# Attention's step: the queries' projection ahead of the first outputs, and the values turned by DMA transposes of their two fp16 parts

## The chip, the cores and the metric

One core of a Trainium2 chip runs the whole kernel. The metric is the device time of one execution in microseconds (us).

## What is computed

The input is x of shape (1, 2048, 256). Four blocks follow each other, each with a layer norm ahead and a residual add behind: attention a, a mixture of experts (ffn), attention b, and the same mixture of experts again. The change touches attention a alone:

```python
def _mxfp4_matmul(x, codes, scales, block_size=32):
    w = codes * jnp.repeat(scales, block_size, axis=0)
    return x @ w

q = _mxfp4_matmul(x, wq_codes, wq_scales) + bq      # k, v alike
# 16 heads of 128, S = 2048
scores = jnp.einsum('bqhd,bkhd->bhqk', q, k) / jnp.sqrt(jnp.float32(HEAD_DIM))
attn = jax.nn.softmax(scores, axis=-1)
out = jnp.einsum('bhqk,bkhd->bqhd', attn, v).reshape(B, S, NUM_HEADS * HEAD_DIM)
return _mxfp4_matmul(out, wo_codes, wo_scales) + bo

x = x + _L0_attn_a_ref(_layernorm(x, axis=-1), ...)
```

## The kernel before

Attention a runs over 16 heads with 4 blocks of 512 queries each: 64 steps, numbered n, each a head hh and a block b. A step has four tiles t of 128 queries. Numbers of fp32 size are held as two fp16 parts, "hi" (the rounded value) and "lo" (the rest), and a product is three matmuls: hi by hi, hi by lo, lo by hi.

In a step, for each tile: TensorE makes the scores against 2048 keys in two halves (`score`, L462; the banks a_scores_front, two of them in turn, and the single a_scores_back). VectorE takes the maximum of each half (`maximum`, L720) and negates it (`negate`, L724). ScalarE takes the exponentials from the banks (`exponentials`, L625) and rounds them to the hi part (`exps_hi`, L637). The lo part is made by GpSimd for tiles 0 and 1 and by VectorE for tiles 2 and 3 (that of tile 3 in the next step). SyncE turns both parts by DMA transposes of 128x2048 (`turn`, L372), so that keys lie on the partitions. The product of exponentials and values (`values`, L475) lies in three pieces: the first 14 matmuls at the end of the next step (`first_values`), 18 and 16 more in the step after that (`values(1, ...)`, `last_values`), all into the bank a_out. Then `out_hi` and `out_lo` split the result, `outputs` (L484) multiplies it by wo, two tiles at a time and again in the bank a_out, and VectorE adds each pair to the residual (`add_first`, `add_second`, L754, L760), of which `add_first` frees the bank for the second pair (ya_added).

Each step also makes one block of 512 of the keys, of the values and of the queries to come, all in one bank, a_proj (`mbank`, L281), by `project` (L449, six matmuls of 512 columns). `value_block` (L318) says which block of values. The projections give features on the partitions, which is right for keys and queries. The values must lie with keys on the partitions: ScalarE stores the projection in fp32 in a_values_by_feature (`store_values`, L603), TensorE turns it by four fp32 transposes against the identity back into a_proj (`turn_values`, L457), and ScalarE and VectorE split that into values_hi and values_lo (L608, L695).

No planner sets the order: each engine runs its own `step` in the order written (TensorE L515, ScalarE L652, VectorE L774, GpSimd L432, SyncE L376) and waits on semaphores that count. `run` (L328) unrolls the first and the last pair of heads and loops over the six between; SyncE's steps are all unrolled. SyncE starts a step when `pv_done` says that the turned tiles of two steps before have been used.

Of the kernel before, what the change touches and what calls it, by code (L numbers as in the profile page):

```python
# [17 lines left out]
FP32 = mybir.dt.float32  # L18
# [30 lines left out]
class Shared:  # L49
# [176 lines left out]
def attention_stage(nc, S, x_in, ident_in, wqkv_codes, wqkv_scales, wo_codes, wo_scales, bo):  # L226
# [13 lines left out]
    with ExitStack() as ctx:  # L240
# [7 lines left out]
        Ql = [sb(f"queries_lo{i}", [P, TB], FP16) for i in range(2)]  # L248
        vft = sb("values_by_feature", [P, TB], FP32)
        both = sb("exponentials", [P, 2 * TOK], FP32)  # L250
# [36 lines left out]

        exps_ready, e_hi, v_stored = sem("exps_ready"), sem("e_hi"), sem("v_stored")
        v_hi, q_hi, k_hi, o_hi = sem("v_hi"), sem("q_hi"), sem("k_hi"), sem("o_hi")
# [57 lines left out]
        def _(sp):  # L347
# [24 lines left out]
            def turn(T, part, q, t):  # L372

                return sp.dma_start_transpose(T[q][:, :, t * P:(t + 1) * P], part[t % 2][:, :])

            def step(n, pair, m):  # L376
                hh, b, qq = at(m)

                since(sp, pv_done, n - 1)
                for t in range(TPB):  # L380
                    sp.wait_ge(e_hi, n * TPB + (t + 1))
                    turn(Th, Eh, qq, t).then_inc(turned_hi[t], 16)
                    if t < 2:
                        sp.wait_ge(e_lo_pool, n * 2 + (t + 1))
                    else:
                        sp.wait_ge(e_lo_dve, n * 2 + (t - 1))
                    turn(Tl, El, qq, t).then_inc(turned_lo[t], 16)
                    h = pair * 2 + hh
                    if b == 0 and t == 1 and h + 1 < NH:
                        sp.wait_ge(wo_split, h + 1)  # L390
                        load_o(h + 1)
                    if b == 0 and t == 2 and h + 2 < NH:
                        sp.wait_ge(w_split, h + 2)
                        load_qkv(h + 2)
# [53 lines left out]
        def _(pe):  # L448
# [7 lines left out]

            def turn_values(bank=mbank):  # L457
                for i in range(TPB):
                    mm = pe.transpose(bank[:, i * P:(i + 1) * P], vft[:, i * P:(i + 1) * P], S.ident[:, :])
                mm.then_inc(v_turned, 1)  # L460

            def score(n, t, half, hh, qq):  # L462
# [44 lines left out]

            def first_values(n, hv, qv):

                since(pe, yb_added, n - 1)  # L510
                for t in range(TPB):
                    pe.wait_ge(turned_hi[t], n * 16)
                values(0, hv, qv)

            def step(n, pair, m, first, last):  # L515
# [15 lines left out]
                if first and m == 1:  # L531
                    pe.wait_ge(v_stored, 3)
                    turn_values(obank)
# [22 lines left out]
                if first and m == 0:  # L556
                    pe.wait_ge(v_stored, 2)
                    turn_values(obank)
# [14 lines left out]
                if first and m == 0:  # L573
                    pe.wait_ge(v_lo, 2)
                    project(V, 0, 1, v_made, obank)
                if has_first:
                    first_values(n, h1, q1)

# [23 lines left out]
        def _(act):  # L602
            def store_values(i, count, bank=mbank):  # L603

                act.wait_ge(v_made, count)
                act.activation(vft[:, :], bank[:, :], ACT.Identity, bias=bias[i][:, V:V + 1]).then_inc(v_stored, 1)

            def values_hi(i, b, count, bank=mbank):  # L608
                act.wait_ge(v_turned, count)
                act.activation(Vh[i][:, b * TPB:(b + 1) * TPB, :].rearrange("p t d -> p (t d)"), bank[:, :],  # L610
                               ACT.Copy).then_inc(v_hi, 1)

# [39 lines left out]
            def step(n, pair, m, first, last):  # L652
# [4 lines left out]
                exponentials(n, 0, qq)  # L657
                if first and m == 1:
                    values_hi(0, 1, 3, obank)
                if makes_values:  # L660
                    store_values(iv, blocks_made(n))
                exps_hi(n, 0)

                if makes_values:
                    values_hi(iv, bv, blocks_made(n))
                exponentials(n, 1, qq)
# [3 lines left out]
                if first and m == 0:  # L670
                    store_values(0, 2, obank)

# [3 lines left out]
                exps_hi(n, 2)  # L676
                if first and m == 0:
                    values_hi(0, 0, 2, obank)

                if not last:  # L680
# [3 lines left out]
                if first and m == 0:  # L684
                    store_values(0, 3, obank)

# [7 lines left out]
        def _(dve):  # L694
            def values_lo(i, b, count, bank=mbank):  # L695
                tiles = lambda v: v[i][:, b * TPB:(b + 1) * TPB, :].rearrange("p t d -> p (t d)")
# [77 lines left out]
            def step(n, pair, m, first, last):  # L774
# [8 lines left out]
                if first and m == 1:  # L783
                    values_lo(0, 1, 3, obank)
                if has_first:
# [5 lines left out]
                if not (last and b >= 2):  # L791
                    values_lo(iv, bv, blocks_made(n))
                if has_rest:
# [5 lines left out]
                if has_rest:  # L799
                    add_first(n, b2)  # L800
                    add_second(n, b2)
                if not (last and b == NB - 1):
                    queries_lo(hq, qn, n + 2)

                maximum(n, 3, 0)
                maximum(n, 3, 1)
                negate(n, 3)
                if first and m == 0:
                    values_lo(0, 0, 2, obank)
                if not last:  # L810
# [1217 lines left out]
```

## Time and profile before

| what | us |
|---|---|
| median of 3 runs (2869.67 to 2879.72) | 2878.86 |
| the profiled execution | 2879.03 |
| its span, from the first to the last instruction | 2877.2 |
| TensorE busy (matmuls), of that span | 2723.5 |
| VectorE busy | 2041.0 |
| ScalarE busy | 1623.8 |
| GpSimd busy | 1252.4 |

The mean granted clock of TensorE is 0.976 of full speed. Attention a fills the span to about 1790 us. PE is TensorE's matmuls, PEld its weight loads, DVE VectorE, ACT ScalarE, POOL GpSimd, SP SyncE, whose entries in the timeline are the issuing of DMAs. The ends of matmuls are modelled: a matmul of 512 columns is shown with 0.38 us, while the next one starts 0.22 us after it, so starts say what TensorE spends. "Idle before" names the engine whose work ended the wait.

### The profile page before, as it was taken

To read this page: it belongs to the slowest core of one execution; us is meant where nothing else is said; L and a number is where in the kernel's file an instruction comes from. 1 tells how busy PE (TensorE), PEld (TensorE's weight loads), DVE (VectorE), ACT (ScalarE), POOL (GpSimd) and SP (SyncE) were. 2 spreads that over 40 slices of the span, in tenths; PEclk is the share of its full clock that TensorE was granted. 3 is DMA by queue.
4 is the path that set the end of the run, shared out by engine and by line. 5 is a ranking of instruction groups with operands and counts; after the bars stand their busy time and mean duration, and the time that the engine had idled before them with its cause. 6 is when DMAs were issued, how large, how long until landed. Compare 5 with 4: busy or idle time off the path is not lost. (4 is left out here: it accounts for less than half of the span.)

```text
span 2877.2 us, 39331 instructions
## 1 busy us (share of the span) xinstructions
PE 2723.5 (95%) x14112; PEld 1718.4 (60%) x14112; DVE 2041.0 (71%) x2696; ACT 1623.8 (56%) x2193; POOL 1252.4 (44%) x918
## 2 busy tenths in 40 slices
PE   5999999999999999999999998999999785999999
PEld 2444444444444444444444444788888675798888
DVE  6777777777777777776776775986666566996665
ACT  5767767776777677776777775532222343432222
POOL 3433433433433434434434332376555242386554
PEclk9999999999999999999999999999999876999999
DMA  4999889989899898898998997152322111162332
GB/s 124 161 163 171 164 164 159 168 164 163 165 171 155 165 179 145 167 177 147 171 175 152 160 161 142 50 134 72 90 80 55 45 30 45 45 150 66 80 92 72
DMA packets 1099053, 369.74 MB, mean 129 GB/s; under 512 B 1069552, under 2 KB 1081200, under 8 KB 1092848
## 3 DMA queue, kind: packets, MB, share of 16 engines
q1 hardware_dynamic: 1098864, 367.34, 65.6%
q8 instruction: 103, 1.69, 0.2%
q14 instruction: 86, 0.70, 0.1%
HBM read 94.11 MB, written 4.72 MB: 34 GB/s over the span
## 5 line engine op out<-in xcount | busy, mean ns | idle before, releaser
L423 POOL TENSOR_TENSOR a_exponentials_lo<-a_exponentials,a_exponentials_hi 128x1024 f16<-128x1024 f32 x128 | 273.0, 2133 | 1038.7 <-ACT a_exponentials_hi L644 1038.7
L644 ACT ACTIVATE a_exponentials_hi<-a_exponentials 128x2048 f16<-128x2048 f32 x256 | 488.9, 1910 | 2.2
L634 ACT ACTIVATE a_exponentials<-a_scores_front,a_negmax 128x1024 f32<-128x1024 f32 x256 | 284.8, 1112 | 314.0 <-DVE a_negmax L727 314.0
L722 DVE TENSOR_REDUCE a_halfmax<-a_scores_front 128x1 f32<-128x1024 f32 x256 | 312.8, 1222 | 201.4 <-PE a_scores_front L471 201.3
L479 PE MATMUL a_out<-a_turned_hi,a_values_hi 128*128 128x512 f16 x1008 | 382.0, 379 | 0.0
L479 PE MATMUL a_out<-a_turned_hi,a_values_lo 128*128 128x512 f16 x1008 | 382.0, 379 | 0.0
L722 DVE TENSOR_REDUCE a_halfmax<-a_scores_back 128x1 f32<-128x1024 f32 x256 | 312.8, 1222 | 18.4 <-PE a_scores_back L471 5.9
L1059 POOL TENSOR_TENSOR mr_e_inner_lo<-mr_e_inner,mr_e_inner_hi 128x512 fp32r<-128x512 f32 x160 | 219.3, 1370 | 236.8 <-ACT mr_e_inner_hi L1289 236.8
L1119 PE MATMUL mr_banks<-normed_hi,mr_e_w_hi 128*128 128x512 f32 x768 | 303.8, 396 | 1.4 <-ACT mr_weights_by_expert L1278 1.4
L1119 PE MATMUL mr_banks<-normed_lo,mr_e_w_hi 128*128 128x512 f32 x768 | 302.2, 393 | 0.0
L1119 PE MATMUL mr_banks<-normed_hi,mr_e_w_lo 128*128 128x512 f32 x768 | 300.4, 391 | 0.0
L740 DVE TENSOR_TENSOR a_exponentials_lo<-a_exponentials,a_exponentials_hi 128x2048 f16<-128x2048 f32 x128 | 295.0, 2304 | 1.9 <-ACT a_exponentials_hi L644 1.9
L634 ACT ACTIVATE a_exponentials<-a_scores_back,a_negmax 128x1024 f32<-128x1024 f32 x256 | 283.2, 1106 | 0.0
L424 POOL TENSOR_TENSOR a_exponentials_lo<-a_exponentials,a_exponentials_hi 128x1024 f16<-128x1024 f32 x128 | 273.2, 2134 | 0.0
L1289 ACT ACTIVATE mr_e_inner_hi<-mr_e_inner 128x512 fp32r<-128x512 f32 x156 | 98.4, 631 | 299.7 <-DVE mr_e_inner L1449 282.6
L1443 DVE TENSOR_TENSOR mr_e_inner<-mr_e_silu,mr_banks 128x512 f32<-128x512 f32 x160 | 110.0, 687 | 207.4 <-PE mr_banks L1119 207.2
L479 PE MATMUL a_out<-a_turned_lo,a_values_hi 128*128 128x512 f16 x1008 | 227.8, 379 | 0.0
L471 PE MATMUL a_scores_front<-a_keys_hi,a_queries_hi 128*128 128x512 f16 x512 | 195.5, 382 | 10.5 <-issue 9.0
L471 PE MATMUL a_scores_back<-a_keys_hi,a_queries_hi 128*128 128x512 f16 x512 | 194.6, 380 | 10.6 <-ACT a_exponentials L634 10.6
L1438 DVE TENSOR_TENSOR residual<-residual,mr_banks 128x1024 f32<-128x1024 f32 x160 | 195.0, 1219 | 13.1 <-PE mr_banks L1156 13.1
L471 PE MATMUL a_scores_back<-a_keys_hi,a_queries_lo 128*128 128x512 f16 x512 | 194.8, 380 | 0.0
L471 PE MATMUL a_scores_back<-a_keys_lo,a_queries_hi 128*128 128x512 f16 x512 | 194.6, 380 | 0.0
(291 smaller groups left out, 5980.6 us busy)
## 6 DMA issues: line engine op xcount, KB each, us to landing
mr_weights_by_feature<-weights_by_expert SPq DMA_DIRECT2D x30, 768.0 KB, 6.9
mr_e_raw<-in_experts_w SPq DMA_DIRECT2D x48, 384.0 KB, 3.2
mr_weights_by_feature<-weights_by_expert SPq DMA_DIRECT2D x28, 512.0 KB, 7.3
mr_weights_by_feature<-weights_by_expert SPq DMA_DIRECT2D x38, 256.0 KB, 5.0
a_codes<-in_wqkv_codes SPq DMA_DIRECT2D x16, 385.5 KB, 4.2
a_scales<-in_wqkv_scales SPq DMA_DIRECT2D x16, 384.0 KB, 4.4
a_turned_hi<-a_exponentials_hi SPq DMA_TRANSPOSE x256, 4.7
a_turned_lo<-a_exponentials_lo SPq DMA_TRANSPOSE x256, 5.0
```

Of the source, the lines that this page charges most:

```text
L423: pool.tensor_tensor(El[t][:, 0:HALF], E[t][:, 0:HALF], Eh[t][:, 0:HALF], ALU.subtract)
L424: pool.tensor_tensor(El[t][:, HALF:], E[t][:, HALF:], Eh[t][:, HALF:], ALU.subtract).then_inc(e_lo_pool, 1)
L471: mm = pe.matmul(bank[:, c * TB:(c + 1) * TB], q[qq][:, t * P:(t + 1) * P], k[hh][:, cols], start=(q is Qh and k is Kh), stop=(q is Ql))
L479: mm = pe.matmul(bank, (Vh if v == "h" else Vl)[hv][:, kt, :], (Th if e == "hi" else Tl)[qv][:, kt, :], start=(i == 0), stop=(i == len(PV) ...
L634: act.activation(E[t % 2][:, keys], half_of(t, half), ACT.Exp, bias=negmax[:, t:t + 1], scale=SCALE, accum_out=rowsum[qq][:, t, half:half ...
L644: act.activation(Eh[t % 2][:, :], E[t % 2][:, :], ACT.Copy).then_inc(e_hi, 1)
L722: dve.tensor_reduce(halfmax[:, t, half:half + 1], half_of(t, half), AX.X, ALU.max).then_inc(half_ready, 1)
L740: dve.tensor_tensor(El[i][:, :], E[i][:, :], Eh[i][:, :], ALU.subtract).then_inc(e_lo_dve, 1)
L1059: pool.tensor_tensor(X.Hl[q][:, :], X.h[q][:, :], fp(X.Hh[q][:, :]), ALU.subtract).then_inc(X.inner_lo, 1)
L1119: mm = pe.matmul(bank, w[i][:, cols], x[:, c, block_of(b)], start=(c == 0 and k == 0), stop=(c == KC - 1 and k == 2))
L1438: dve.tensor_tensor(x, x, out_ps[q], ALU.add).then_inc(X.out_added, 1)
L1443: dve.tensor_tensor(X.h[q][:, :], X.a[q][:, :], up_ps[q], ALU.mult).then_inc(X.up_used, 1)
```

## The change

TensorE's `turn_values` and its fp32 tile are gone. ScalarE now rounds the projection of the values, with the bias, straight to an fp16 tile a_values_by_feature_hi, and VectorE subtracts that from the bank into a_values_by_feature_lo. SyncE turns each by a DMA transpose of 128x512 into values_hi and values_lo, in each step behind the transposes of tile 0 (in step 0 two more pairs, behind those of tiles 2 and 3). There is one such pair of tiles, so ScalarE waits until the pair of the block before has been turned. TensorE waits for v_turned ahead of `values(1, ...)` and, where b is 1, ahead of the first values. In TensorE's step the queries' projection moves ahead of the first outputs, and the front scores of tile 3 move between the first and the second outputs. In VectorE's step `queries_lo` and `add_second` move behind the front maximum of tile 3.

```diff
-        vft = sb("values_by_feature", [P, TB], FP32)
+        vfh, vfl = sb("values_by_feature_hi", [P, TB], FP16), sb("values_by_feature_lo", [P, TB], FP16)
...
+            def turn_values(i, b, count):
+                tiles = slice(b * TPB, (b + 1) * TPB)
+                sp.wait_ge(v_hi, count)
+                sp.dma_start_transpose(Vh[i][:, tiles, :], vfh[:, :]).then_inc(v_turned, 16)
+                sp.wait_ge(v_lo, count)
+                sp.dma_start_transpose(Vl[i][:, tiles, :], vfl[:, :]).then_inc(v_turned, 16)
...
                     turn(Tl, El, qq, t).then_inc(turned_lo[t], 16)
+                    if t == 0 and n < STEPS - 2:
+                        turn_values(*value_block(m), blocks_made(n))
+                    if n == 0 and t >= 2:
+                        turn_values(0, t - 2, t)
...
-            def turn_values(bank=mbank):
-                for i in range(TPB):
-                    mm = pe.transpose(bank[:, i * P:(i + 1) * P], vft[:, i * P:(i + 1) * P], S.ident[:, :])
-                mm.then_inc(v_turned, 1)
...
-            def first_values(n, hv, qv):
+            def first_values(n, hv, qv, count):
                 since(pe, yb_added, n - 1)
+                if count is not None:
+                    pe.wait_ge(v_turned, count)
...
                 if has_rest:
+                    pe.wait_ge(v_turned, 32 * NH * NB if last and b >= 2 else n * 32 + 64)
                     values(1, h2, q2)
 
                 score(n, 1, 0, hh, qq)
                 score(n, 1, 1, hh, qq)
-                if makes_values:
-                    pe.wait_ge(v_stored, blocks_made(n))
-                    turn_values()
...
                 score(n, 2, 0, hh, qq)
                 score(n, 2, 1, hh, qq)
+                if makes_values:
+                    pe.wait_ge(v_lo, blocks_made(n))
+                if makes_query:
+                    hq, bq, _ = at(m + 1)
+                    project(Q, hq, bq, q_made)
                 if has_rest:
                     pe.wait_ge(o_lo, n - 1)
                     if b == 2:
                         pe.wait_ge(wo_split, pair * 2 + (hh + 1))
                     outputs(obank, 0, h2, ya_made)
-                if makes_values:
-                    pe.wait_ge(v_lo, blocks_made(n))
...
-                if makes_query:
-                    hq, bq, _ = at(m + 1)
-                    project(Q, hq, bq, q_made)
+
+                score(n, 3, 0, hh, qq)
                 if has_rest:
                     pe.wait_ge(ya_added, n - 1)
                     outputs(obank, 2, h2, yb_made)
-
-                score(n, 3, 0, hh, qq)
                 score(n, 3, 1, hh, qq)
...
                 if has_first:
-                    first_values(n, h1, q1)
+                    first_values(n, h1, q1, n * 32 + 32 if b == 1 else None)
...
-            def store_values(i, count, bank=mbank):
+            def values_hi(i, count, bank=mbank):
                 act.wait_ge(v_made, count)
-                act.activation(vft[:, :], bank[:, :], ACT.Identity, bias=bias[i][:, V:V + 1]).then_inc(v_stored, 1)
-
-            def values_hi(i, b, count, bank=mbank):
-                act.wait_ge(v_turned, count)
-                act.activation(Vh[i][:, b * TPB:(b + 1) * TPB, :].rearrange("p t d -> p (t d)"), bank[:, :],
-                               ACT.Copy).then_inc(v_hi, 1)
+                since(act, v_turned, count * 32 - 32)
+                act.activation(vfh[:, :], bank[:, :], ACT.Identity, bias=bias[i][:, V:V + 1]).then_inc(v_hi, 1)
...
-                dve.tensor_tensor(tiles(Vl), bank[:, :], tiles(Vh), ALU.subtract).then_inc(v_lo, 1)
+                dve.scalar_tensor_tensor(out=vfl[:, :], in0=bank[:, :], scalar=bias[i][:, V:V + 1],
+                                         in1=vfh[:, :], op0=ALU.add, op1=ALU.subtract).then_inc(v_lo, 1)
...
                 if has_rest:
                     add_first(n, b2)
-                    add_second(n, b2)
+
+                maximum(n, 3, 0)
                 if not (last and b == NB - 1):
                     queries_lo(hq, qn, n + 2)
-
-                maximum(n, 3, 0)
+                if has_rest:
+                    add_second(n, b2)
                 maximum(n, 3, 1)
```

## Rows read from the trace of the kernel before

**Rows 1.** Steady stretch: busy us of each engine, granted clock, DMA share, GB/s

```profile
800.00:1000.00 200.00, 195.84 (x952) 95.56 (x951) 143.01 (x174) 141.76 (x183) 81.55 (x44) 1.00 0.92 165
```

**Rows 2.** Timeline of ScalarE: start, us, engine, line, operation, tiles, idle before and releaser

```profile
924.76 1.11 ACT L634 ACTIVATE a_exponentials<-a_scores_front,a_negmax 128x1024 f32<-128x1024 f32 x1 [1.70 <-DVE a_negmax L727]
...
926.95 0.68 ACT L619 ACTIVATE a_queries_hi<-a_proj,a_bias 128x512 f16<-128x512 f32 x1
...
981.13 0.68 ACT L619 ACTIVATE a_queries_hi<-a_proj,a_bias 128x512 f16<-128x512 f32 x1
...
987.57 1.91 ACT L644 ACTIVATE a_exponentials_hi<-a_exponentials 128x2048 f16<-128x2048 f32 x1
991.78 1.11 ACT L634 ACTIVATE a_exponentials<-a_scores_front,a_negmax 128x1024 f32<-128x1024 f32 x1 [2.30 <-DVE a_negmax L727]
```

**Rows 3.** Timeline of TensorE in one step

```profile
916.57 0.60 PE L459 MATMUL a_proj<-identity_sb,a_values_by_feature 128*128 128x128 f32 x4
917.01 3.62 PE L479 MATMUL a_out<-a_turned_lo,a_values_hi 128*128 128x512 f16 x16
...
922.84 0.38 PE L471 MATMUL a_scores_back<-a_keys_hi,a_queries_lo 128*128 128x512 f16 x1
...
923.76 0.39 PE L453 MATMUL a_proj<-a_normed_hi,a_wqkv_hi 128*128 128x512 f16 x1
...
924.85 0.38 PE L453 MATMUL a_proj<-a_normed_hi,a_wqkv_lo 128*128 128x512 f16 x1
925.56 0.39 PE L489 MATMUL a_out<-a_wo_hi,a_out_hi 128*128 128x256 f32 x1 [0.34 <-DVE residual L769]
...
926.38 0.39 PE L471 MATMUL a_scores_front<-a_keys_hi,a_queries_hi 128*128 128x512 f16 x1
...
928.98 0.38 PE L453 MATMUL a_proj<-a_normed_hi,a_wqkv_hi 128*128 128x512 f16 x1
```

**Rows 4.** Timeline of VectorE in the same step

```profile
921.29 0.69 DVE L712 TENSOR_TENSOR a_out_lo<-a_out,a_out_hi 128x512 fp32r<-128x512 f32 x1 [2.45 <-ACT a_out_hi L623]
...
924.51 0.21 DVE L727 TENSOR_SCALAR a_negmax<-a_halfmax 128x1 f32<-128x1 f32 x1
924.64 0.86 DVE L769 SCALAR_TENSOR_TENSOR residual<-a_out,a_rowsum_inverse,residual 128x256 f32<-128x256 f32 x2
...
927.67 0.75 DVE L707 SCALAR_TENSOR_TENSOR a_queries_lo<-a_proj,a_bias,a_queries_hi 128x512 f16<-128x512 f32 x1 [0.22 <-ACT a_queries_hi L619]
928.34 1.22 DVE L722 TENSOR_REDUCE a_halfmax<-a_scores_front 128x1 f32<-128x1024 f32 x1
929.47 1.22 DVE L722 TENSOR_REDUCE a_halfmax<-a_scores_back 128x1 f32<-128x1024 f32 x1
```

**Rows 5.** Groups of instructions of attention: count, busy us, mean ns, idle before

```profile
L459 PE MATMUL a_proj<-identity_sb,a_values_by_feature 128*128 128x128 f32 x248 | 37.7, 275 | 0.0
```

**Rows 6.** Slices of 1 us, columns as in rows 1

```profile
971.00:972.00 1.00, 1.00 (x8) 0.57 (x7) 1.00 (x1) 0.60 (x1) 1.00 (x2) 1.00 0.00 0
...
975.00:976.00 1.00, 1.00 (x7) 0.46 (x5) 0.53 (x1) 1.00 (x2) 0.00 (x0) 1.00 0.00 0
...
986.00:987.00 1.00, 1.00 (x6) 0.46 (x5) 1.00 (x2) 1.00 (x3) 1.00 (x2) 1.00 1.17 223
```

**Rows 7.** Timeline of SyncE's queue in the same step: start, us of issue

```profile
920.65 1.84 SPq L374 DMA_TRANSPOSE a_turned_hi<-a_exponentials_hi  x1
...
925.44 1.97 SPq L374 DMA_TRANSPOSE a_turned_hi<-a_exponentials_hi  x1
```

**Rows 8.** The page's DMA issues: count, KB each, median us to landing

```profile
a_codes<-in_wqkv_codes SPq DMA_DIRECT2D x16, 385.5 KB, 4.2
...
a_turned_hi<-a_exponentials_hi SPq DMA_TRANSPOSE x256, 4.7
```

**Rows 9.** Timeline of SyncE's queue in the first steps

```profile
71.16 1.74 SPq L374 DMA_TRANSPOSE a_turned_lo<-a_exponentials_lo  x1
```

**Rows 10.** Timeline of ScalarE in the first steps

```profile
73.74 1.11 ACT L634 ACTIVATE a_exponentials<-a_scores_front,a_negmax 128x1024 f32<-128x1024 f32 x1 [1.74 <-DVE a_negmax L727]
```

More of the change, by code:

```diff
@@ L286, in attention_stage @@
         ya_made, yb_made = sem("ya_made"), sem("yb_made")
-        exps_ready, e_hi, v_stored = sem("exps_ready"), sem("e_hi"), sem("v_stored")
+        exps_ready, e_hi = sem("exps_ready"), sem("e_hi")
         v_hi, q_hi, k_hi, o_hi = sem("v_hi"), sem("q_hi"), sem("k_hi"), sem("o_hi")
@@ L530, in step @@
                     project(V, iv, bv, v_made)
-                if first and m == 1:
-                    pe.wait_ge(v_stored, 3)
-                    turn_values(obank)
                 if has_rest:
+                    pe.wait_ge(v_turned, 32 * NH * NB if last and b >= 2 else n * 32 + 64)
                     values(1, h2, q2)
@@ L553, in step @@
                     outputs(obank, 0, h2, ya_made)
-                if makes_values:
-                    pe.wait_ge(v_lo, blocks_made(n))
-                if first and m == 0:
-                    pe.wait_ge(v_stored, 2)
-                    turn_values(obank)
-                if makes_query:
-                    hq, bq, _ = at(m + 1)
-                    project(Q, hq, bq, q_made)
+                score(n, 3, 0, hh, qq)
                 if has_rest:
@@ L575, in step @@
                     project(V, 0, 1, v_made, obank)
+                if first and m == 1:
+                    pe.wait_ge(v_lo, 3)
                 if has_first:
-                    first_values(n, h1, q1)
+                    first_values(n, h1, q1, n * 32 + 32 if b == 1 else None)
             run(pe, step)
@@ L657, in step @@
                 exponentials(n, 0, qq)
-                if first and m == 1:
-                    values_hi(0, 1, 3, obank)
                 if makes_values:
-                    store_values(iv, blocks_made(n))
+                    values_hi(iv, blocks_made(n))
                 exps_hi(n, 0)
-                if makes_values:
-                    values_hi(iv, bv, blocks_made(n))
                 exponentials(n, 1, qq)
@@ L670, in step @@
                 if first and m == 0:
-                    store_values(0, 2, obank)
+                    values_hi(0, 2, obank)
                 exponentials(n, 2, qq)
@@ L676, in step @@
                 exps_hi(n, 2)
-                if first and m == 0:
-                    values_hi(0, 0, 2, obank)
                 if not last:
@@ L684, in step @@
                 if first and m == 0:
-                    store_values(0, 3, obank)
+                    values_hi(0, 3, obank)
             run(act, step)
@@ L694, in _, with values_lo @@
         def _(dve):
-            def values_lo(i, b, count, bank=mbank):
-                tiles = lambda v: v[i][:, b * TPB:(b + 1) * TPB, :].rearrange("p t d -> p (t d)")
+            def values_lo(i, count, bank=mbank):
                 dve.wait_ge(v_hi, count)
-                dve.tensor_tensor(tiles(Vl), bank[:, :], tiles(Vh), ALU.subtract).then_inc(v_lo, 1)
+                dve.scalar_tensor_tensor(out=vfl[:, :], in0=bank[:, :], scalar=bias[i][:, V:V + 1],
+                                         in1=vfh[:, :], op0=ALU.add, op1=ALU.subtract).then_inc(v_lo, 1)
             def keys_lo(i, b, count, bank=mbank):
@@ L783, in step @@
                 if first and m == 1:
-                    values_lo(0, 1, 3, obank)
+                    values_lo(0, 3, obank)
                 if has_first:
@@ L791, in step @@
                 if not (last and b >= 2):
-                    values_lo(iv, bv, blocks_made(n))
+                    values_lo(iv, blocks_made(n))
                 if has_rest:
@@ L808, in step @@
                 if first and m == 0:
-                    values_lo(0, 0, 2, obank)
+                    values_lo(0, 2, obank)
                 if not last:
```

## The prediction, made before the changed kernel ran

> **What bounds the kernel now.** I read the busy time by stretches first. In a steady stretch of attention, 800 to 1000 us, TensorE is busy 195.8 of 200 us at a granted clock of 1.00, VectorE 143, ScalarE 142, and the DMA engines show a share of 0.92 [rows 1]. So a microsecond taken from TensorE's queue there is a microsecond of the kernel, unless another engine's chain is right behind. Then the timelines of one step, since attention is 64 near-identical steps (16 heads by 4 blocks): two starts of the queries' high part 54.18 us apart over two steps give a period of 27.09 us [rows 2]. In TensorE's timeline [rows 3] the matmuls follow each other without a hole, (922.84 - 917.01) / 27 = 0.216 us per 512-column fp16 matmul, and two things stand out: the four transposes of the values at 916.57, and one hole, 0.34 us idle before the second pair of outputs at 925.56, released by VectorE's residual add.
>
> **The change part by part.** The sum is made against the profiled execution (2879.03 us, span 2877.2), which lies 0.17 us above the median of 2878.86. I count from S, the moment when the scores of tile 2 are issued: 922.84 + 0.22 = 923.06.
>
> Removed transposes. The four begin at 916.57 and the following work begins at 917.01 [rows 3]: 0.44 us of TensorE per step. ScalarE's two passes over the values become one (0.60 us less), VectorE's subtraction gains a bias term (0.75 against 0.68 us, as queries_lo is of that form [rows 4]); both engines have idle time around them, so I cost both at nothing. All 62 steps with a values block lose the transposes, 60 of them in the steady part.
>
> The Trainium skill, page "TensorE: Matmul & The Clock Gate", section on the PE-mode transpose, gives about 275 ns for one 128x128 transpose in a kernel; the trace has the same 275 ns as the mean duration of one [rows 5]. By that figure the four would be worth 1.10 us, where the starts say 0.44.
>
> The hole before the second outputs. Outputs in flow take 923.76 - 923.06 = 0.70 us. The queries' projection ends at 924.85 + 0.22 = 925.07, so the scores of tile 3 could start at 925.77; they start at 926.38 [rows 3]. The wait costs 0.61 us, more than its recorded 0.34, since the restart is not overlapped. In the new order the projection (1.30 us) stands ahead of the first outputs: these are issued from S+1.30 to S+2.00, and their last result is there at S+2.16. VectorE's add_first starts then (it has been free since its negation at 924.51 + 0.21, S+1.66), takes 0.86, ends at S+3.06 [rows 4], and the second outputs could go at S+3.12 (0.06 from 925.50 to 925.56). Meanwhile TensorE has the front scores of tile 3 until S+3.30. The wait is covered, with 0.18 us to spare: gain 0.61 us.
>
> What is late next. TensorE's next wait is that for q_lo ahead of the keys' projection, as they share the bank a_proj. Before, queries_lo was over at 928.42 and the projection began at 928.98 [rows 3, 4]. Now TensorE arrives at S+2.00 + 1.30 + 0.70 + 1.30 = S+5.30. queries_lo is moved behind the front maximum of tile 3: that needs the front scores (S+3.46 with the last matmul's latency), runs S+3.50 to 4.63 (1.13 us, as 928.34 less the next start); queries_hi starts 2.19 us after the exponentials of tile 2, as at 926.95 against 924.76 [rows 2]. Those started at S+1.70; counted from S they come 0.08 later, at S+1.78, since VectorE's out_lo at 921.29 hangs on ScalarE and not on the TensorE time saved; so queries_hi ends at S+4.65, queries_lo at S+5.44, and TensorE starts at S+5.50. That is a new wait of 0.20 us. The keys' projection thus starts at S+5.50 where it was at 928.98 - 923.06 = S+5.92: 0.42 gained, and with the transposes 0.86 per step. Bounds for the new wait: nothing, if VectorE's pieces overlap as closely as its best neighbours, and 0.61, the size of the wait that it replaces. I take 0.20. Queued behind it are the first values of the previous step and the next step's scores, all of which shift together. add_second moves behind queries_lo, S+5.3 to 6.2, and the back maximum of tile 3 then ends at S+7.4 (930.7, S+7.6, before), so the exponentials of tile 3 are not later.
>
> The added DMAs. SyncE gets two transposes of 128x512 per step, between the low part of tile 0 and the high part of tile 1. Its waits there (v_hi, v_lo) are long fulfilled. 2 x 131 KB at the 223 GB/s of a full slice is 1.2 us; in the same step the DMA engines stand still in five slices in a row, 971 to 976 [rows 6]. Issue: a large one holds SyncE for 1.84 or 1.97 us [rows 7]; a small one lies between a quarter of that and all of it, and I take 0.9, as SyncE seems held by the transfers. The high part of tile 1, issued at 925.44, S+2.38, is then issued at S+4.2 and lands 4.7 us later [rows 8], S+8.9. Who needs it is exps_hi of tile 3: it stood 6.44 us after queries_hi (987.57 against 981.13 [rows 2]), S+10.3, and comes to S+10.0. So 1.1 us to spare, and ScalarE had another 2.30 us of idle time behind it at 991.78. TensorE's new waits on v_turned ahead of values(1) ask for transposes issued a step earlier, and ScalarE's, ahead of values_hi with exps_hi and the next exponentials behind it, for those of the step before too: nothing in the steady part. The wait for v_lo ahead of the queries' projection is fulfilled too, as values_lo stands two instructions ahead of the maximum of tile 2. Steps that also load weights have less room; the bound is in the rival below.
>
> The start. values_hi now also waits until the previous block's two transposes have landed, since there is one pair of staging tiles. In steps 0 and 1 three blocks come close together. The block of step 1 waits for that of block 1, which SyncE issues behind the low part of tile 3, itself issued at 71.16 [rows 9] and some 2.7 us earlier in the new order, as VectorE no longer waits there. I get 68.5 + 1.7 + 1.8 of issue and about 3 to land, 75.0; then values_hi 0.6 and exps_hi 1.9; the next exponentials start at 77.6 where they were at 73.74 [rows 10]. Cost 4 us, between -3 (only VectorE's earlier start counts) and 8 (both the waits of step 0 and step 1 in full).
>
> Sum: 60 steps x 0.86 = 51.6, two last steps x 0.6 = 1.2, start -4: 48.8 less. 2879.0 - 48.8 = 2830.2 us.
>
> **The rivals.**
> - A wait re-forms. The covers are 0.18 us for the outputs and below nothing for the keys. If VectorE's adds, or the queries' low part, come 0.4 us later than I place them, TensorE gives back what the reordering won and only the transposes are left: 60 x 0.44 - 4 = 22, 2857 us. For it: two tight meetings in one step. Chance 0.18.
> - No new wait and no cost at the start: 60 x 1.05 + 1.2 = 64, 2815 us. Chance 0.12.
> - The saved time all reappears as waiting because the exponentials' chain, which hangs on ScalarE and VectorE, sets the period: 2879 us. Against it: ScalarE's idle time before most exponentials, 2.30 us at 991.78 [rows 2]. Chance 0.05.
> - Slower: the transposes become the bound. If a small transpose costs the queue as much as a large one (524 KB at 223 GB/s, 2.35 us), a step needs 27.09 - 5.0 of standstill + 4.7 = 26.8 us, and the projections' weights, codes and scales of 385 KB each in one step of four [rows 8], take 3.5 us, 0.9 on average: 27.7 us, 0.6 above the period, 62 x 0.6 = 37, 2916 us. It would show as ScalarE waiting for turned_hi. It decides from 26.2 - 22.1 - 0.9 = 3.2 us for the pair on; by bytes it is 1.2. Chance 0.06.
> - A transpose holds TensorE for its whole recorded 275 ns: 4 x 0.275 = 1.10 in place of 0.44, another 41 us gained, 2789 us. The starts speak against it. Chance 0.01. This is what the page named above would give.
>
> **How the numbers follow.** The forecast has the remaining 0.58, with 2818 to 2845 around it. The range 2814 to 2858 takes in the first two rivals and the bounds of the new wait and of the start; it leaves out about 0.15. A difference of 0.5% (14.4 us) is about what a measurement of this kernel can tell from none. Faster by more than that: the forecast and the first two rivals and the last, less their tails, 0.86; within: 0.08; slower: 0.06.
>
> **What would show it.** The period between two queries_hi should be 26.2 us; 26.6 means that a wait re-formed, and the idle time before the outputs or before the a_proj matmuls in the groups of lines names it. Idle before L489 by the residual should be near zero, and a new idle time of some 0.15 to 0.2 us per step should stand before the keys' projection, released by a_queries_lo. If ScalarE's exponentials_hi waits for a DMA, the slower rival is at work. The DMA share should rise to about 1.0, with standstill left in each step. The prediction would be wrong if the add after the first outputs starts later than S+2.3, or if issuing a small transpose takes 1.5 us and more.

## The result, and the profile after

| | before | changed |
|---|---|---|
| median of 4 runs, us | 2879.29 | 2835.49 |
| lowest to highest | 2869.67 to 2879.92 | 2833.24 to 2837.09 |
| span of the profiled execution | 2877.2 | 2831.4 |
| TensorE, VectorE, ScalarE busy | 2723.5, 2041.0, 1623.8 | 2691.3, 2042.2, 1583.2 |

The ratio on record is 0.9861, with a 95% interval of 0.9844 to 0.9878. The medians differ by 43.8 us (a ratio of 0.9848) and the profiled spans by 45.8, while 0.9861 stands for 40 us. The kernel before varies more than the changed one: executed again beside the experiments it had medians of 2875.19 us (9 executions) and 2876.09 (11), from 2869.75 to 2881.41. So the change is worth 40 to 46 us, and the figures below split up the 45.8 of the two profiled executions. The forecast was 2830, 5.5 us below the measured time.

The same steady stretch as in [rows 1], of the changed kernel (total, busy us of TensorE, its weight loads, VectorE, ScalarE and GpSimd, granted clock, DMA share, GB/s):

```profile
800.00:1000.00 200.00, 199.43 (x962) 95.92 (x960) 151.60 (x188) 142.88 (x182) 82.42 (x44) 1.00 1.01 181
```

TensorE is now busy 199.4 of 200 us where it was 195.8, still at the upper clock level, and the DMA engines' share has gone from 0.92 to 1.01. Two starts of the queries' high part, and what follows the second in ScalarE's timeline:

```profile
962.97 0.69 ACT L617 ACTIVATE a_queries_hi<-a_proj,a_bias 128x512 f16<-128x512 f32 x1
...
989.16 0.68 ACT L617 ACTIVATE a_queries_hi<-a_proj,a_bias 128x512 f16<-128x512 f32 x1
...
995.79 1.91 ACT L642 ACTIVATE a_exponentials_hi<-a_exponentials 128x2048 f16<-128x2048 f32 x1 [0.66 <-DMA a_turned_hi<-a_exponentials_hi]
999.32 1.11 ACT L632 ACTIVATE a_exponentials<-a_scores_front,a_negmax 128x1024 f32<-128x1024 f32 x1 [1.62 <-DVE a_negmax L718]
```

The period is 26.19 us (989.16 - 962.97), where it was 27.09 [rows 2]. One step of TensorE, to be held against [rows 3]:

```profile
985.02 0.38 PE L477 MATMUL a_scores_back<-a_keys_hi,a_queries_lo 128*128 128x512 f16 x1
985.24 0.38 PE L464 MATMUL a_proj<-a_normed_hi,a_wqkv_hi 128*128 128x512 f16 x1
...
986.35 0.47 PE L495 MATMUL a_out<-a_wo_hi,a_out_hi 128*128 128x256 f32 x1
...
987.25 0.39 PE L477 MATMUL a_scores_front<-a_keys_hi,a_queries_hi 128*128 128x512 f16 x1
...
988.38 0.46 PE L495 MATMUL a_out<-a_wo_hi,a_out_hi 128*128 128x256 f32 x1
...
989.32 0.39 PE L477 MATMUL a_scores_back<-a_keys_hi,a_queries_hi 128*128 128x512 f16 x1
...
990.70 0.39 PE L464 MATMUL a_proj<-a_normed_hi,a_wqkv_hi 128*128 128x512 f16 x1
```

The transposes are gone (13856 matmuls in the kernel, 256 fewer). S, the end of tile 2's scores, is 985.02 + 0.22 = 985.24. The queries' projection starts there, the first outputs at S+1.3, the front scores of tile 3 at S+2.0, the second outputs at S+3.14 without an idle time, and the keys' projection at 990.70, S+5.46. VectorE meanwhile, against [rows 4]:

```profile
987.44 0.88 DVE L760 SCALAR_TENSOR_TENSOR residual<-a_out,a_rowsum_inverse,residual 128x256 f32<-128x256 f32 x2 [0.51 <-PE a_out L495]
988.75 1.23 DVE L713 TENSOR_REDUCE a_halfmax<-a_scores_front 128x1 f32<-128x1024 f32 x1 [0.43 <-PE a_scores_front L477]
989.89 0.74 DVE L698 SCALAR_TENSOR_TENSOR a_queries_lo<-a_proj,a_bias,a_queries_hi 128x512 f16<-128x512 f32 x1
```

add_first starts at S+2.20 and queries_lo ends at S+5.39, ahead of the keys' projection.

Where the 45.8 us came from is read from three starts of queries_hi in each kernel: the one made before step 0, the one made in step 1, and the one made in step 62. Before:

```profile
31.05 0.69 ACT L619 ACTIVATE a_queries_hi<-a_proj,a_bias 128x512 f16<-128x512 f32 x1 [0.61 <-PE a_proj L453]
...
81.65 0.69 ACT L619 ACTIVATE a_queries_hi<-a_proj,a_bias 128x512 f16<-128x512 f32 x1
...
1739.66 0.69 ACT L619 ACTIVATE a_queries_hi<-a_proj,a_bias 128x512 f16<-128x512 f32 x1
```

After, with the three values_hi that waited:

```profile
32.84 0.69 ACT L617 ACTIVATE a_queries_hi<-a_proj,a_bias 128x512 f16<-128x512 f32 x1 [0.61 <-PE a_proj L464]
...
53.93 0.69 ACT L609 ACTIVATE a_values_by_feature_hi<-a_out,a_bias 128x512 f16<-128x512 f32 x1 [5.63 <-DMA a_values_lo<-a_values_by_feature_lo]
...
72.13 0.69 ACT L609 ACTIVATE a_values_by_feature_hi<-a_out,a_bias 128x512 f16<-128x512 f32 x1 [5.13 <-DMA a_values_lo<-a_values_by_feature_lo]
...
83.11 0.69 ACT L609 ACTIVATE a_values_by_feature_hi<-a_proj,a_bias 128x512 f16<-128x512 f32 x1 [6.86 <-DMA a_values_lo<-a_values_by_feature_lo]
...
94.39 0.68 ACT L617 ACTIVATE a_queries_hi<-a_proj,a_bias 128x512 f16<-128x512 f32 x1
...
1697.32 0.69 ACT L617 ACTIVATE a_queries_hi<-a_proj,a_bias 128x512 f16<-128x512 f32 x1
```

| stretch | before | after | gained |
|---|---|---|---|
| up to the queries made before step 0 | 31.05 | 32.84 | -1.8 |
| from there to step 1 (the start) | 50.60 | 61.55 | -10.95 |
| from step 1 to step 62 | 1658.01 | 1602.93 | 55.1 |
| from there to the end, the other stages among it | 1137.5 | 1134.1 | 3.4 |

The first and the last row are not the change's: in the kernels below they lie between 31.1 and 33.5 us and between 1131.5 and 1138.7 us, whichever way the values are turned.

### The profile page after: what moved, and what is told of

It reads as the page before. It is cut to its first block and busy times, and to the rows that moved or that the text cites. A ratio compares the mean times of both kernels' runs of the same rounds, so it can differ in the third digit from the quotient of the medians.

```text
span 2831.4 us, 39008 instructions
## 1 busy us (share of the span) xinstructions
PE 2691.3 (95%) x13856; PEld 1686.9 (60%) x13856; DVE 2042.2 (72%) x2696; ACT 1583.2 (56%) x2129; POOL 1252.8 (44%) x918
## 5 line engine op out<-in xcount | busy, mean ns | idle before, releaser
L642 ACT ACTIVATE a_exponentials_hi<-a_exponentials 128x2048 f16<-128x2048 f32 x256 | 489.7, 1913 | 55.0 <-DMA a_turned_hi<-a_exponentials_hi 54.5
L731 DVE TENSOR_TENSOR a_exponentials_lo<-a_exponentials,a_exponentials_hi 128x2048 f16<-128x2048 f32 x128 | 302.5, 2363 | 2.9 <-ACT a_exponentials_hi L642 1.9
L477 PE MATMUL a_scores_back<-a_keys_hi,a_queries_hi 128*128 128x512 f16 x512 | 196.2, 383 | 26.4 <-ACT a_exponentials L632 26.1
```

The costliest lines, as they stand in the source:

```text
L477: mm = pe.matmul(bank[:, c * TB:(c + 1) * TB], q[qq][:, t * P:(t + 1) * P], k[hh][:, cols], start=(q is Qh and k is Kh), stop=(q is Ql))
L642: act.activation(Eh[t % 2][:, :], E[t % 2][:, :], ACT.Copy).then_inc(e_hi, 1)
L731: dve.tensor_tensor(El[i][:, :], E[i][:, :], Eh[i][:, :], ALU.subtract).then_inc(e_lo_dve, 1)
```

## The experiments

Theory 1 was that of the prediction: TensorE's queue sets the period, each microsecond taken from it counts, and the next meetings are those with VectorE's add and with queries_lo; the start is lengthened by waits for the one pair of staging tiles. Theory 2: the DMA stream (SyncE's queue) is or becomes the bound. The ratios below are to the kernel before, executed again beside the experiments (2875.19 us with the first four runs, 2876.09 with the other three: two_late, pair_doubled and outputs_adjacent), with 95% intervals.

### Each half of the change alone

order_only puts the new orders of TensorE and VectorE into the kernel before, which goes on turning the values on TensorE:

```diff
                 score(n, 2, 1, hh, qq)
+                if makes_values:
+                    pe.wait_ge(v_lo, blocks_made(n))
...
+                    project(Q, hq, bq, q_made)
...
                     outputs(obank, 0, h2, ya_made)
...
-                    project(Q, hq, bq, q_made)
+
+                score(n, 3, 0, hh, qq)
                 if has_rest:
                     pe.wait_ge(ya_added, n - 1)
                     outputs(obank, 2, h2, yb_made)
-
-                score(n, 3, 0, hh, qq)
...
                     add_first(n, b2)
-                    add_second(n, b2)
+
+                maximum(n, 3, 0)
                 if not (last and b == NB - 1):
                     queries_lo(hq, qn, n + 2)
-
-                maximum(n, 3, 0)
+                if has_rest:
+                    add_second(n, b2)
```

> The kernel before with the orders of the change on TensorE and VectorE, while TensorE still turns the values. Theory 1 (two separate gains on TensorE's queue): the hole before the second outputs goes, the keys' projection starts 5.46 us after the end of tile 2's scores where it was 5.92, the period is 27.09 - 0.46 = 26.63 us, no loss at the start: 2879.3 - 28 to 31 = 2850. Rival (the exponentials' chain through ScalarE and VectorE stands right behind TensorE, so one gain alone brings little, or the reordering brings all): a period of 27.0 (2875) or of 26.2 (2822).

Measured: 2859.6 us, ratio 0.9943 (0.9922 to 0.9963), span 2857.3. Two starts of queries_hi two steps apart, and the group of the outputs' first matmuls:

```profile
969.04 0.68 ACT L619 ACTIVATE a_queries_hi<-a_proj,a_bias 128x512 f16<-128x512 f32 x1
...
1022.28 0.69 ACT L619 ACTIVATE a_queries_hi<-a_proj,a_bias 128x512 f16<-128x512 f32 x1
```

```profile
L489 PE MATMUL a_out<-a_wo_hi,a_out_hi 128*128 128x256 f32 x252 | 93.7, 372 | 0.4 <-DVE residual L769 0.4
```

The period is 26.62 us, which is the 26.63 of theory 1 and neither 27.0 nor 26.2, and the idle time before the outputs went from 21.8 to 0.4 us in 252 matmuls. The time, however, is 9 us above the expected 2850: the start lost a little (59.42 us from the queries_hi made in step 0 to that made in step 2, where it was 58.42), and the loop's edges (last section) cost some 3.7 us more than before. So the theory gave the period and the sum over the stage was too simple.

dma_turn_only is the changed kernel with the old orders on both engines:

```diff
-                    project(Q, hq, bq, q_made)
...
                     outputs(obank, 0, h2, ya_made)
-
-                score(n, 3, 0, hh, qq)
...
+                    project(Q, hq, bq, q_made)
                 if has_rest:
                     pe.wait_ge(ya_added, n - 1)
                     outputs(obank, 2, h2, yb_made)
+
+                score(n, 3, 0, hh, qq)
...
                     add_first(n, b2)
-
-                maximum(n, 3, 0)
+                    add_second(n, b2)
                 if not (last and b == NB - 1):
                     queries_lo(hq, qn, n + 2)
-                if has_rest:
-                    add_second(n, b2)
+
+                maximum(n, 3, 0)
```

> The changed kernel with the old orders on TensorE and VectorE: the values are turned by DMA, the queries' projection stands behind the first outputs. Theory 1: TensorE saves 0.44 us per step, the hole before the second outputs is back at 0.3 us recorded idle time, the period is 26.65 us, and the start costs 11 us: 2879.3 - 61 x 0.44 + 11 = 2863. Rival (the DMA stream sets the period once the small pairs are in it): a period of 27.0 or more, 2885 or more, with ScalarE's waits for turned_hi growing beyond the 54.5 us of the changed kernel.

Measured: 2860.7 us, ratio 0.9948 (0.9928 to 0.9968), span 2858.5.

```profile
974.11 0.68 ACT L617 ACTIVATE a_queries_hi<-a_proj,a_bias 128x512 f16<-128x512 f32 x1
...
1027.44 0.68 ACT L617 ACTIVATE a_queries_hi<-a_proj,a_bias 128x512 f16<-128x512 f32 x1
```

```profile
L495 PE MATMUL a_out<-a_wo_hi,a_out_hi 128*128 128x256 f32 x252 | 89.4, 355 | 23.3 <-DVE residual L760 23.3
```

The period is 26.67 us, 0.42 under 27.09 where the starts of the four transposes had said 0.44, and the hole before the outputs is back with 23.3 us. A DMA bound at this pace would have shown here, with all the new DMAs in the stream: it did not, and exponentials_hi waited 23.4 us for turned high parts, less than the 54.5 of the changed kernel. The start took 60.30 us. The two halves add up: 0.47 + 0.42 = 0.89, and together the period fell by 0.90.

### The start

two_staging gives the values two pairs of staging tiles in turn, each with its own v_turned:

```diff
-        vfh, vfl = sb("values_by_feature_hi", [P, TB], FP16), sb("values_by_feature_lo", [P, TB], FP16)
+        vfh = [sb(f"values_by_feature_hi{i}", [P, TB], FP16) for i in range(2)]
+        vfl = [sb(f"values_by_feature_lo{i}", [P, TB], FP16) for i in range(2)]
...
-                since(act, v_turned, count * 32 - 32)
-                act.activation(vfh[:, :], bank[:, :], ACT.Identity, bias=bias[i][:, V:V + 1]).then_inc(v_hi, 1)
+                since(act, v_turned[s], count * 16 - 32 + 16 * s)
+                act.activation(vfh[s][:, :], bank[:, :], ACT.Identity, bias=bias[i][:, V:V + 1]).then_inc(v_hi, 1)
```

> The changed kernel with two pairs of staging tiles for the values in place of one, so that a block waits only for the pair of two blocks before. Everything else as changed. Theory 1 (the start's loss is ScalarE waiting for the one pair, 17.6 us in three waits in the profile of the changed kernel): the three waits go, the time between the queries' high part made before step 0 and the one made in step 1 falls from 61.55 us back to some 50 to 52 (50.60 in the kernel before), the period of a step stays 26.18 to 26.2, and the whole is 10 to 12 us under the changed kernel's 2835.5: 2824. Rival (the start is slow because SyncE issues three small pairs among the large transposes there, whatever waits for them): the waits move to exponentials_hi or to the low parts, the start stays near 61 us and the time at 2833 to 2836.

Measured: 2821.0 us, ratio 0.9810 (0.9791 to 0.9829), span 2817.7. ScalarE in its first two steps (values_hi is L620, queries_hi L628):

```profile
32.92 0.69 ACT L628 ACTIVATE a_queries_hi<-a_proj,a_bias 128x512 f16<-128x512 f32 x1 [0.61 <-PE a_proj L470]
...
48.28 0.67 ACT L620 ACTIVATE a_values_by_feature_hi<-a_out,a_bias 128x512 f16<-128x512 f32 x1
...
59.59 0.67 ACT L620 ACTIVATE a_values_by_feature_hi<-a_out,a_bias 128x512 f16<-128x512 f32 x1
...
68.83 0.68 ACT L620 ACTIVATE a_values_by_feature_hi<-a_proj,a_bias 128x512 f16<-128x512 f32 x1
...
82.22 0.69 ACT L628 ACTIVATE a_queries_hi<-a_proj,a_bias 128x512 f16<-128x512 f32 x1
```

No values_hi waits any more, and the start takes 82.22 - 32.92 = 49.30 us, 12.25 under the changed kernel and 1.3 under the kernel before. SyncE issues the same small pairs at the same places, so the rival, that the pairs themselves slow the start, falls. This version beats both kernels; its interval lies below that of the changed kernel.

A second thing differs between the two. In the changed kernel TensorE stands three times for long in these steps, 6.40, 7.13 and 7.43 us ahead of back scores that wait for exponentials, and each time its granted clock falls from 1.00 to 0.50, the lower level, during the wait. In two_staging only one wait (6.7 us) is of that length. Over the start the granted clock is 0.81 in the changed kernel and 0.90 both in two_staging and in the kernel before, and the 132 recorded matmuls are busy for 35.96 us in the changed kernel and for 33.12 in two_staging. So some 3 us of TensorE's work, by estimate, come from the slower clock behind the waits and not from the waits themselves. No run separates the two; two_staging takes both away.

### What covers what

outputs_adjacent takes the front scores of tile 3 out from between the two outputs:

```diff
-                score(n, 3, 0, hh, qq)
                 if has_rest:
                     pe.wait_ge(ya_added, n - 1)
                     outputs(obank, 2, h2, yb_made)
+                score(n, 3, 0, hh, qq)
                 score(n, 3, 1, hh, qq)
```

> The changed kernel with the front scores of tile 3 behind the second outputs again; the queries' projection stays ahead of the first. Theory 1 (the front scores are the cover of the residual add, and queries_lo hangs on them): with S the end of tile 2's scores, the second outputs wait until S+3.1 in place of going at S+2.0, the front scores end at S+5.2, their maximum at S+6.5, queries_lo at S+7.2, and the keys' projection starts at S+7.25 where it was at S+5.46: the period rises by 1.8 us to 28.0, 2945 us. Rival (only TensorE's own wait counts, VectorE's order behind it does not): the keys' projection at S+6.5, a period of 27.2, 2900. Second rival (the cover does not matter, as TensorE would wait for q_lo anyway): 26.3, 2843.

Measured: 2956.9 us, ratio 1.0277 (1.0249 to 1.0305). TensorE in one step, then VectorE:

```profile
968.84 0.38 PE L464 MATMUL a_proj<-a_normed_hi,a_wqkv_hi 128*128 128x512 f16 x1
...
971.98 0.39 PE L495 MATMUL a_out<-a_wo_hi,a_out_hi 128*128 128x256 f32 x1 [0.97 <-DVE residual L760]
...
976.24 0.39 PE L464 MATMUL a_proj<-a_normed_hi,a_wqkv_hi 128*128 128x512 f16 x1 [0.68 <-DVE a_queries_lo L698]
```

```profile
971.04 0.88 DVE L760 SCALAR_TENSOR_TENSOR residual<-a_out,a_rowsum_inverse,residual 128x256 f32<-128x256 f32 x2 [0.52 <-PE a_out L495]
974.30 1.22 DVE L713 TENSOR_REDUCE a_halfmax<-a_scores_front 128x1 f32<-128x1024 f32 x1 [2.38 <-PE a_scores_front L477]
975.44 0.74 DVE L698 SCALAR_TENSOR_TENSOR a_queries_lo<-a_proj,a_bias,a_queries_hi 128x512 f16<-128x512 f32 x1
```

S is 968.84 here. The second outputs wait 0.97 us and go at S+3.14, the maximum of the front scores starts at S+5.5, queries_lo at S+6.6, and the keys' projection starts at 976.24, S+7.40, after a second wait of 0.68 us. Theory 1 had said 3.1 and 7.25; the period of 28.13 is its 28.0, not the 27.2 of TensorE's own wait. The 27.2 is an estimate and not a run; by it, about half of the 1.94 us that this edit costs comes through VectorE (in recorded idle time, 0.68 us beside the 0.97 of the residual add). What stands ahead of queries_lo on VectorE counts beside TensorE's order. The time is 12 us above the expected 2945; 6.5 us of that stand at the loop's five edges, where a period is 2.0 to 2.6 us longer than the others (0.9 to 1.3 in the changed kernel).

dve_old_order tests the same from the other side, with both adds and queries_lo back ahead of the maximum:

```diff
                     add_first(n, b2)
+                    add_second(n, b2)
+                if not (last and b == NB - 1):
+                    queries_lo(hq, qn, n + 2)
 
                 maximum(n, 3, 0)
-                if not (last and b == NB - 1):
-                    queries_lo(hq, qn, n + 2)
-                if has_rest:
-                    add_second(n, b2)
```

> The changed kernel with VectorE's old order alone: both residual adds and queries_lo ahead of the front maximum of tile 3, TensorE's order as changed. Theory 1 (TensorE's next meeting is that with queries_lo for the bank a_proj): VectorE now waits for the second outputs before queries_lo, which ends 5.7 to 5.8 us after the end of tile 2's scores in place of 5.4, and the front maximum of tile 3 comes 2 us later, so the exponentials of tile 3 come some 0.6 us later. The period rises by 0.2 to 0.4 us to 26.4 to 26.6: 2848 to 2860. Rival (TensorE has room there, VectorE's order does not matter): 26.18 and 2835.

Measured: 2853.2 us, ratio 0.9921 (0.9898 to 0.9945).

```profile
973.28 0.69 ACT L617 ACTIVATE a_queries_hi<-a_proj,a_bias 128x512 f16<-128x512 f32 x1
...
1026.38 0.69 ACT L617 ACTIVATE a_queries_hi<-a_proj,a_bias 128x512 f16<-128x512 f32 x1
```

The period is 26.55 us, within what theory 1 expected and 0.36 above the changed kernel. TensorE's order without VectorE's brings 26.67 - 26.55 = 0.12 us (against dma_turn_only), and VectorE's on top of it 0.36.

### The DMA stream

In the changed kernel SyncE's queue reads so around the values' pair:

```profile
987.24 1.71 SPq L379 DMA_TRANSPOSE a_values_hi<-a_values_by_feature_hi  x1
989.00 2.22 SPq L381 DMA_TRANSPOSE a_values_lo<-a_values_by_feature_lo  x1
991.26 1.93 SPq L374 DMA_TRANSPOSE a_turned_hi<-a_exponentials_hi  x1
```

The pair takes 1.71 and 2.22 us of issue here, and the high part of tile 1 is issued at 991.26, S+6.0. It held up exps_hi of tile 3 at 995.79 (shown above, 0.66 us idle), in sum 54.5 us over the stage. two_late asks whether that costs anything: it is two_staging with the pair one tile later.

```diff
-                    if t == 0 and n < STEPS - 2:
+                    if t == 1 and n < STEPS - 2:
```

> The kernel with two pairs of staging tiles, and each step's pair of small transposes issued behind the low part of tile 1 in place of tile 0, so that the high part of tile 1 is not held up. Theory 1 (exponentials_hi's wait for turned_hi, 60.1 us in 59 waits, lies in front of idle time of ScalarE and costs nothing): that wait falls to under 10 us, the period stays 26.18 to 26.2, the time stays that of two_staging, 2821, within 4 us. Rival (ScalarE's wait for the DMA is on the path): up to 1 us per step less, down to 2770; at a third of that, 2800.

Measured: 2824.4 us, ratio 0.9808 (0.9785 to 0.9831). ScalarE's waits for the high parts in attention, of two_staging and of two_late (us in total, times, longest):

```profile
ACT a_exponentials_hi L653 <- DMA a_turned_hi<-a_exponentials_hi: 60.1, 59, 1.7
```

```profile
ACT a_exponentials_hi L653 <- DMA a_turned_hi<-a_exponentials_hi: 2.3, 8, 0.4
```

60.1 us of waiting went to 2.3, and the time did not move (the intervals of the two versions overlap almost wholly). ScalarE had idle time behind that wait anyhow (1.62 us at 999.32 in the changed kernel), and there the wait went: its idle time ahead of the front exponentials, for a_negmax, is 389.2 us in two_staging and 445.3 in two_late.

pair_doubled doubles the cost in question, in the changed kernel:

```diff
                 sp.dma_start_transpose(Vl[i][:, tiles, :], vfl[:, :]).then_inc(v_turned, 16)
+                if count > 3:
+                    sp.wait_ge(spare_set if count == 4 else spared, 1 if count == 4 else (count - 4) * 32)
+                    for k in range(2):
+                        sp.dma_start_transpose(spare[k][:, :, :], spare[2][:, :, :].rearrange("p t d -> p (t d)")).then_inc(spared, 16)
```

> The changed kernel with two more transposes of 128x512 per step from step 1 on, of an idle tile into idle tiles, right behind the pair of the values: the cost in question doubled. Theory 1 (SyncE's queue is what comes next behind TensorE: a small transpose holds it 1.27 us, four steps leave it idle for only 2.69 + 3.23 + 2.78 + 0.41 = 9.1 us, and 8 more issues take 10.2): the queue gets over its edge, exponentials_hi waits for turned_hi 3 us and more in most steps, and the period rises by 0.3 to 1 us: 2855 to 2895. Rival (the issues only wait for the DMA engines, and 1.2 us more of transfers per step finds room as the first did): ScalarE waits longer for turned_hi, but the period stays under 26.3 and the time within 5 us of 2835.5.

Measured: 2889.4 us, ratio 1.0048 (1.0032 to 1.0064), slower than the kernel before. SyncE's queue, then the waits in attention:

```profile
966.93 1.48 SPq L381 DMA_TRANSPOSE a_values_hi<-a_values_by_feature_hi  x1
968.46 1.26 SPq L383 DMA_TRANSPOSE a_values_lo<-a_values_by_feature_lo  x1
969.77 2.76 SPq L387 DMA_TRANSPOSE a_spare<-a_spare  x2
```

```profile
ACT a_exponentials_hi L649 <- DMA a_turned_hi<-a_exponentials_hi: 354.0, 133, 6.9
...
DVE a_exponentials_lo L738 <- DMA a_turned_lo<-a_exponentials_lo: 121.1, 50, 5.5
```

The queue hardly stops: each issue here follows the last by about 0.05 us, and between 200 and 1600 us the gaps above 0.1 us between issues sum to 11 us, where they are 116 in the changed kernel and 341 in the kernel before. exps_hi waits 354.0 us for turned high parts where it waited 54.5, the lateness reaches VectorE's low parts (121.1 us), and through the exponentials TensorE (66.3 us idle before the back scores, 26.1 in the changed kernel). From step 3 to step 61 the mean period is (1723.08 - 148.04) / 58 = 27.16 us by the starts of queries_hi, against (1672.84 - 147.34) / 58 = 26.30 in the changed kernel: 0.86 us for one more pair. So theory 2 is wrong for the change and right one pair further: the stream had room for one pair and not for two. The pair takes 2.5 us of issue by the medians, and with the second one 5.5 us in the step shown; the slower rival of the prediction had put the edge at 3.2. Whether the issues or the transfers behind them fill up first was not separated: over the same 1400 us the DMA engines move 183 GB/s at a share of 1.02, against 180 at 1.00.

## Why the prediction was right, and where it was off

- **TensorE sets the period.** Right. The transposes brought 0.42 us alone where I had 0.44, and the orders 0.47 where I had 0.42 (0.61 less the new wait of 0.20).
- **The hole before the second outputs.** Right: 0.4 us of idle time in place of 21.8, and outputs_adjacent shows what covers it. add_first started at S+2.20, as placed. The end of the range in which a wait re-forms did not come.
- **The new wait for q_lo.** Right in place, a little smaller: the keys' projection starts at S+5.46, forecast S+5.50. Of the wait, 20.5 us stand at the weight loads ahead of that projection, and 0.3 at its matmuls.
- **The period**: 0.90 less, forecast 0.86. Over steps 1 to 62 that gives 55.1 us where the terms of steps 2 to 63 summed to 52.8; 4.3 us of it are the loop's five edges, which I had left out.
- **The added DMAs.** Right that they are hidden, wrong in the room left. I placed the issue of a small transpose at 0.9 us; the median is 1.27 (1.26 for the low parts), and in the step shown it is 1.71 and 2.22. So the high part of tile 1 was issued at S+6.0 there and not S+4.2, and in place of 1.1 us to spare it came 0.66 too late. Two of my signs thus came up although the gain was there: exponentials_hi waited for a DMA (54.5 us), and 23 of the 107 small issues between 200 and 1600 us took 1.5 us and more. Neither told of a slower kernel: what decided was whether idle time lay behind the wait. The sum stood because idle time of ScalarE lay behind it, which I had named. The DMA share rose to 1.01 as said, with room for less than one more pair.
- **The start.** This is the term that failed. I put it at 4 us, between -3 and 8, and it measured 10.95, outside its own bounds; two_staging gave it back with 1.3 on top. I followed only the block made in step 1 (it waited 6.86 us, at 83.11) and took the others to be hidden. But block 2 of the order waited 5.63 us at 53.93, for the very first pair, which SyncE issues only behind the low part of tile 0:

```profile
49.49 1.83 SPq L379 DMA_TRANSPOSE a_values_hi<-a_values_by_feature_hi  x1
```

and the next waited 5.13 us at 72.13. TensorE is busy for only 35.96 of these 61.55 us, and the chain of scores, maxima and exponentials sets the pace. Of the 17.6 us of waiting, 12.25 came through against two_staging, a part of it by the lower clock; what hid the rest was not looked into.
- **The sum.** 52.8 - 4 = 48.8 us forecast, 43.8 measured (45.8 by the spans, 40 by the ratio on record). The start took 7 us more than its term, the steps gave 2 us more than theirs, and the stretches that the change does not touch gave 1.6; the medians differ by 2 us less than the two profiled spans. The total is closer than its parts, and the 1.6 us are luck.
- **The rival figure of 275 ns per transpose** fell: dma_turn_only shows 0.42 us for four. The Trainium skill's page "TensorE: Matmul & The Clock Gate" (PE-mode transpose) gives about 275 ns as the duration of one of 128x128 in a kernel. The trace records the same duration for the fp32 ones here [rows 5], and yet four in a row held the queue for 0.42 us and not for 1.10.

## What to carry to other kernels

Where one in-order engine sets the period, cost an edit by the starts of the instructions around it, and then place each of the next waits against a fixed point of the step; the meeting that comes next (here TensorE's with queries_lo) is worth as much as the hole that goes. A buffer that is ample in the steady state is to be checked in the first steps by itself, where several users come close together: one more pair of tiles of 128x512 gave back 12 us here. Where a wait makes TensorE stand for long, read the granted clock behind it too. And a transfer that is hidden should be doubled once to see how near the edge it is.

## What the runs showed of the hardware that I had not expected

The shortest issue of a DMA transpose of 128x512 is hardly shorter than that of one of 128x2048, with a quarter of the bytes: 1.26 us against 1.32, in the changed kernel between 200 and 1600 us. By the medians the small ones do hold SyncE's queue for less, 1.27 us for values_hi and 1.26 for values_lo, against 1.92 for turned_hi and 2.90 for turned_lo. What lengthens the issues of the large ones was not tried. The landing is shorter for the small ones too, but not in proportion to the bytes (count, median us to landing, the same stretch):

```profile
a_turned_hi<-a_exponentials_hi SPq DMA_TRANSPOSE x213, 4.8
...
a_values_hi<-a_values_by_feature_hi SPq DMA_TRANSPOSE x54, 2.6
```

The loop's edges make TensorE stand for less time once it no longer turns the values. Its waits by "issue" ahead of the front scores between 600 and 1000 us, a stretch with two edges, of order_only and of the changed kernel:

```profile
PE a_scores_front L471 <- issue: 4.5, 2, 2.3
```

```profile
PE a_scores_front L477 <- issue: 0.9, 2, 0.6
```

By the starts of queries_hi, a period across an edge was longer than the others by 1.9 to 2.0 us in the kernel before and by 2.2 to 2.4 in order_only (once 4.0), by 0.9 to 1.3 in the changed kernel and by 0.7 to 1.2 in dma_turn_only. That looks as if it went with the way in which the values are turned and not with the order. But outputs_adjacent, which turns them by DMA as well, has 2.0 to 2.6: there TensorE waits by "issue" for 0.5 to 1.2 us at an edge and then another 0.4 to 1.7 us ahead of back scores, for exponentials. VectorE, too, waits by "issue" at the edges in the kernels that turn by DMA (20.1 us in five waits in the changed kernel, 26.6 in outputs_adjacent), and not in the kernel before or in order_only. So TensorE's small wait by "issue" goes with the DMA turn in these runs, and what an edge costs in all depends on the order too. The cause of either was not tried.
